# Starting the experts behind the gate products, with expert 0 weighted one pass later and the second bias added as a column

**Profiler page.** How to read it: one execution, slowest core, us unless ns; L and a number is a source line. 1 busy time by engine, 2 the same in 40 slices (tenths; PEclk the granted TensorE clock), 3 DMA queues, 4 the chain that set the end, 5 groups by cost and what they waited for, 6 DMA issues and landing times.

```text
span 1715.8 us, 32136 instructions
## 1 busy us (share of the span) xinstructions
PE 1417.6 (83%) x10708; PEld 921.1 (54%) x10708; DVE 1242.0 (72%) x2568; ACT 998.4 (58%) x1812; POOL 447.7 (26%) x751
## 2 busy tenths in 40 slices
PE   3699998699994764699899999994599999599994
PEld 2355554477773321456565655673355554467773
DVE  3688884677778577777878787753578885667777
ACT  2266667288883672346556545552166667388883
POOL 4122222000001113345555544623122223100000
PEclk8599999699997965899999988997599999789998
DMA  5211110022201245122132212212211110022100
GB/s 145 90 47 45 46 47 3 9 91 74 73 25 42 60 114 124 42 60 63 37 82 64 67 34 58 76 32 86 101 45 45 45 47 8 2 99 74 73 25 25
DMA packets 63686, 99.67 MB, mean 58 GB/s; under 512 B 20011, under 2 KB 43507, under 8 KB 61494
## 3 DMA queue, kind: packets, MB, share of 16 engines
q1 hardware_dynamic: 53910, 80.42, 15.1%
q0 software_dynamic: 8192, 16.79, 3.8%
q10 hardware_dynamic: 1456, 0.80, 0.2%
HBM read 73.39 MB, written 10.69 MB: 49 GB/s over the span
## 4 chain that ended last, share of the span: by engine, by line
PE 60%; DVE 11%; ACT 9%; issue 6%; DMA 6%; DVEq 3%; SPq 3%; ACTq 1%; POOL 1%; POOLq 0%
PE twin L977 10%; PE twin L967 7%; PE twin L824 6%; PE twin L1140 5%; PE twin L802 5%; PE twin L769 4%; ACT arena L1207 4%; DMA ffn<-arena 3%; DVEq L1812 2%; PE twin L1168 2%; PE twin L1156 2%; PE twin L1121 2%; ACT experts L1282 2%; PE twin L1184 2%; PE twin L776 1%
## 5 line engine op out<-in xcount | busy, mean ns | idle before, releaser
L1207 ACT ACTIVATE arena<-twin 128x1024 f32<-128x1024 f32 x288 | 293.8, 1024 | 171.2 <-PE twin L802 169.4
L747 POOL DMA_INDIRECT arena<-kv_rows,IDX x256 | 251.8, 984 | 312.0 <-PE twin L1187 151.9
L1478 DVE TENSOR_REDUCE arena<-twin 128x8 f32<-128x1024 f32 (+1 forms) x160 | 195.3, 1225 | 76.7 <-PE twin L769 42.2
L1527 DVE TENSOR_TENSOR experts<-arena,experts 128x512 fp32r<-128x512 f32 x256 | 171.6, 689 | 71.1 <-ACT experts L1282 71.1
L1280 ACT ACTIVATE arena<-twin,bias 128x512 f32<-128x512 f32 x256 | 185.6, 725 | 46.1 <-PE twin L967 46.0
L967 PE MATMUL twin<-experts,experts 128*128 128x512 f32 x768 | 196.3, 402 | 7.7 <-ACT experts L1282 5.7
L769 PE MATMUL twin<-ffn,ffn 64*128 64x128 f32 (+3 forms) x1152 | 155.2, 352 | 49.9 <-DMA arena<-arena 27.4
L1468 DVE TENSOR_REDUCE arena<-twin 128x2 f32<-128x1024 f32 x128 | 153.0, 1222 | 51.2 <-PE twin L769 47.7
L1282 ACT ACTIVATE experts<-twin,bias 128x512 fp32r<-128x512 f32 x256 | 186.9, 730 | 0.0
L977 PE MATMUL twin<-experts,experts 128*128 128x512 f32 x768 | 182.3, 389 | 0.0
L708 POOL TENSOR_SCALAR_AFFINE_SELECT arena<-arena 128x256 f32<-128x256 f32 x256 | 99.6, 407 | 306.8 <-ACT arena L1207 306.8
(11 more groups left out here) (259 smaller groups left out, 2225.0 us busy)
## 6 DMA issues: line engine op xcount, KB each, us to landing
arena<-wt_rows SPq DMA_DIRECT2D x16, 1024.0 KB, 4.8
arena<-in_L_ffn_w SPq DMA_DIRECT2D x32, 256.0 KB, 5.2
ffn<-q_rows SPq DMA_DIRECT2D x64, 128.0 KB
ffn<-k_rows SPq DMA_DIRECT2D x64, 128.0 KB
XT<-idx_rows SPq DMA_DIRECT2D x16, 512.0 KB, 3.9
q_rows<-ffn SPq DMA_DIRECT2D x8, 512.0 KB, 4.9
k_rows<-ffn SPq DMA_DIRECT2D x4, 1024.0 KB, 9.2
arena<-HN SPq DMA_DIRECT2D x32, 128.0 KB, 2.4
```

The lines of the kernel that those rows point to most:

```text
L747: pool.indirect_dma_start(G[d % GR][:, g, :], None, kv_rows, bass.IndirectOffsetOnAxis(ap=IDX[:, q, k * GB + g:k * GB + g + 1], axis=0))\
L1207: act.activation(PT[(UNITS * buf + u) % PT_RING].rearrange("p s n -> p (s n)"), twin[2 * u % S_RING][:, :], ACT.Exp, scale=float(HD) ** -0 ...
L1478: dve.tensor_reduce(to, scores.rearrange("p (s t k) -> p s t k", s=2, t=to.shape[2]), AX_X, ALU.max).then_inc(max_done, 1)
L1527: dve.tensor_tensor(H1R[tb % 2][1][:, f, :], H1[tb % 2][:, f, :], H1R[tb % 2][0][:, f, :].bitcast(F32), ALU.subtract)\
```

**Old kernel.**

| what | us |
|---|---|
| median of 3 runs (lowest to highest) | 1721.19 (1714.81 to 1726.53) |
| the profiled execution's own time | 1717.98 |
| its span | 1715.8 |
| TensorE (PE) busy | 1417.6 |
| VectorE (DVE) busy | 1242.0 |
| ScalarE (ACT) busy | 998.4 |
| first part: last gate product ends, first expert product starts | 326.4, 346.1 |
| second part: the same | 1487.3, 1507.1 |

**Task.**

```
def _L0_ffn_ref(x, ...):            # H=16 heads, E=8 experts, K=2
    ...
    h = layernorm(x + o, g1, b1)
    probs = softmax(h @ wg)
    topv, topi = top_k(probs, K)
    topv = topv / topv.sum(-1)
    w = (topv[..., None] * one_hot(topi, E)).sum(-2)
    h1 = gelu(einsum('bsd,edf->ebsf', h, w1) + bb1[:, None, None, :])
    y = einsum('ebsf,efd->ebsd', h1, w2) + bb2[:, None, None, :]
    moe = einsum('ebsd,bse->bsd', y, w)
    return layernorm(h + moe, g2, b2)
x = x + 0.5 * ffn(layernorm(x)); x = x + attn(layernorm(x)); x = x + 0.5 * ffn(layernorm(x))
```

**Modification.** The experts' products start behind the gate products. The routing is split in two: softmax and the top-8 values stay ahead of the passes (`dve_gate`), the indices and the weights (`dve_routed`) go between blocks 0 and 1 of pass 0. The weights are transposed with two transposes of 128 x 64, in pass 0 after the second product of block 0. Pass 0 writes its results to `ACC` with no weight; pass 1 multiplies `ACC` by expert 0's weight (`WB0`, a buffer of its own) before it adds its own. The second bias is a column (`bias2`) added in the instruction that applies the weight, so the four `bb2` products and their copies are gone. Passes 0 and 1 are unrolled, and the loop runs over passes 2 to 5. The gain and bias of `HN` go into pass 0, four tiles of each behind each block. The biases are loaded with five DMAs in place of one for `bb1` and one for `bb2`.

```diff
@@ sp_ffn @@
-            sp.wait_ge(wt_ready, NG * (c + 1))
-            sp.dma_start(wt_rows, WT).then_inc(wt_stored, 16)
-            sp.wait_ge(wt_stored, 16 * (c + 1))
-            for e in range(2):
-                sp_weights(sp, c, e, e)
+            sp.wait_ge(wt_ready, c + 1)
+            for h in range(2):
+                sp.dma_start(wt_rows[:, h * L:(h + 1) * L].rearrange("e (t p) -> t e p", p=P), WT[:, h, :]).then_inc(wt_stored, 16)
+            sp.wait_ge(wt_stored, 32 * (c + 1))
+            sp.dma_start(WB0, wt_rows[0:1].rearrange("a t -> (a t)").partition_broadcast(P)).then_inc(wb0_loaded, 16)
+            sp_weights(sp, c, 1, 1)
@@ sp_sel_loads @@
-            sp.dma_start(bb1[:, :, :], ffn["bb1"].rearrange("e (f p) -> p e f", p=P), allow_slow_non_contiguous=True).then_inc(bb1_loaded, 16)
+            for f in range(FC):
+                sp.dma_start(biases[:, :, f], ffn["bb1"][:, f * P:(f + 1) * P].rearrange("e p -> p e"), allow_slow_non_contiguous=True).then_inc(bb1_loaded, 16)
+            sp.dma_start(biases[:, :, FC], ffn["bb2"].rearrange("e p -> p e"), allow_slow_non_contiguous=True).then_inc(bb1_loaded, 16)
@@ pe_ffn @@
-                m = pe.matmul(bank[4][:, t * E:(t + 1) * E], XT[:, t * P:(t + 1) * P], wg[:, :], start=True, stop=True)
+                m = pe.matmul(bank[6][:, t * E:(t + 1) * E], XT[:, t * P:(t + 1) * P], wg[:, :], start=True, stop=True)
             m.then_inc(gate_done, 1)
-            pe.wait_ge(w8_ready, c + 1)
-            for gq in range(NG):
-                for t in range(4):
-                    m = pe.transpose(bank[gq][0:E, t * P:(t + 1) * P], W8[:, 4 * gq + t, :], ident)
-                m.then_inc(w8_turned, 1)
-            for gq in range(NG):
-                pe.wait_ge(wt_ready, NG * c + gq + 1)
-                pe.matmul(bank[4 + gq][:, :], bb2[:, :], WT[:, gq * BANK:(gq + 1) * BANK], start=True, stop=True).then_inc(b2_done, 1)
-            pe.wait_ge(acc0_ready, NG * (c + 1))
             pe.wait_ge(xr2_ready, NG * (c + 1))
             run_experts(pe, pe_expert, c)
@@ run_experts @@
-            with eng.Fori(0, E // 2 - 1) as i:
+            for k in range(2):
+                expert(eng, c, k, k, 0, False)
+            with eng.Fori(1, E // 2 - 1) as i:
@@ pe_expert, behind the second product @@
                     m.then_inc(y_done, 1)
+                    if isinstance(e, int) and e == 0 and tb == 1:
+                        pe.wait_ge(w8_ready, c + 1)
+                        for h in range(2):
+                            m = pe.transpose(bank[7][0:P // 2, h * P:(h + 1) * P],
+                                             W8[:, h * TB:(h + 1) * TB, :].rearrange("p t e -> p (t e)"), ident)
+                        m.then_inc(w8_turned, 1)
@@ act_ffn @@
-            for gq in range(NG):
-                act.wait_ge(w8_turned, NG * c + gq + 1)
-                act.activation(WT[:, gq * BANK:(gq + 1) * BANK], bank[gq][0:E, :], ACT.Copy).then_inc(wt_ready, 1)
-            for gq in range(NG):
-                act.wait_ge(b2_done, NG * c + gq + 1)
-                act.activation(ACC[:, gq * BANK:(gq + 1) * BANK], bank[4 + gq][:, :], ACT.Copy).then_inc(acc0_ready, 1)
             run_experts(act, act_expert, c)
@@ act_expert @@
+                if isinstance(e, int) and e == 0 and tb == 1:
+                    act.wait_ge(w8_turned, c + 1)
+                    act.activation(WT.rearrange("p h t -> p (h t)"), bank[7][0:P // 2, 0:2 * P], ACT.Copy).then_inc(wt_ready, 1)
@@ dve_expert @@
+                if isinstance(e, int) and e == 0 and tb == 0:
+                    dve_routed(dve, c)
                 if tb >= 1:
                     t, k = slice((tb - 1) * BANK, tb * BANK), (tb - 1) % 2
+                    bias2 = bias1[buf][:, FC:FC + 1]
+                    if isinstance(e, int) and e == 0:
+                        g = slice(4 * (tb - 1), 4 * tb)
+                        dve.tensor_tensor(HN[:, g, :], HN[:, g, :], gains[:, 0, :].unsqueeze(1).broadcast_to([P, 4, D]), ALU.mult)
+                        dve.wait_ge(y_done, Y0 + u)
+                        dve.tensor_scalar(ACC[:, t], bank[4 + k][:, :], bias2, None, ALU.add).then_inc(acc_done, 1)
+                        dve.drain()
+                        dve.tensor_tensor(HN[:, g, :], HN[:, g, :], gains[:, 1, :].unsqueeze(1).broadcast_to([P, 4, D]), ALU.add)
+                        if tb == 2:
+                            dve_split(dve, c, e + 1, 1 - buf, visit + buf)
+                        continue
+                    if isinstance(e, int) and e == 1:
+                        if tb == 1:
+                            dve.drain()
+                            dve.wait_ge(wb0_loaded, 16 * (c + 1))
+                        dve.tensor_tensor(ACC[:, t], ACC[:, t], WB0[:, t], ALU.mult)
                     ...
-                    dve.tensor_tensor(YW[k], bank[4 + k][:, :], WB[buf][:, t], ALU.mult).then_inc(acc_done, 1)
+                    dve.scalar_tensor_tensor(YW[k], bank[4 + k][:, :], bias2, WB[buf][:, t], ALU.add, ALU.mult).then_inc(acc_done, 1)
@@ dve_ffn @@
-            (gate, softmax, top-8 values, indices, weights: the lines of dve_gate and dve_routed below)
-            dve.wait_ge(acc0_ready, NG * (c + 1))
-            for k, op in ((0, ALU.mult), (1, ALU.add)):
-                dve.drain()
-                for g in range(NG):
-                    dve.tensor_tensor(HN[:, 4 * g:4 * g + 4, :], HN[:, 4 * g:4 * g + 4, :],
-                                      gains[:, k, :].unsqueeze(1).broadcast_to([P, 4, D]), op)
+            dve_gate(dve, c)
             run_experts(dve, dve_expert, c)
+        def dve_gate(dve, c):
+            dve.wait_ge(gate_done, c + 1)
+            ...
+            for t in range(NT):
+                dve.max(top8[:, t, :], pr[:, t, :])
+            dve.drain()
+        def dve_routed(dve, c):
+            for t in range(NT):
+                dve.max_index(idx8[:, t, :], top8[:, t, :], pr[:, t, :])
+            ...
+            dve.tensor_tensor(W8[:, :, :], oh[:, 0, :, :], per_tile(2), ALU.mult).then_inc(w8_ready, 1)
```

More of the change, by code:

```diff
@@ L284, in build @@
         gain_col = sb("gain_col", [P, 2])
-        bb1 = sb("bb1", [P, E, FC])
-        bb2 = sb("bb2", [E, D])
-        bias1 = [sb(f"bias1_{i}", [P, FC]) for i in range(2)]
+        biases = sb("biases", [P, E, FC + 1])
+        bias1 = [sb(f"bias1_{i}", [P, FC + 1]) for i in range(2)]
         WKV = sb("WKV", [P, 2 * DR + DC])
@@ L339, in build @@
         W2R = [[view("experts", (FC, D), F32R) for part in range(2)] for i in range(2)]
-        WT = view("experts", (TOK,), rows=E)
+        WT = view("experts", (2, P), rows=P // 2)
+        WB0 = view("experts", (TOK,))
         WB = [view("experts", (TOK,)) for i in range(2)]
@@ L427, in build @@
         o_done, gate_done, lg_ready, eg_ready, w8_ready = (sem(n) for n in ("o_done", "gate_done", "lg_ready", "eg_ready", "w8_ready"))
-        w8_turned, wt_ready, b2_done, acc0_ready = (sem(n) for n in ("w8_turned", "wt_ready", "b2_done", "acc0_ready"))
+        w8_turned, wt_ready, wb0_loaded = (sem(n) for n in ("w8_turned", "wt_ready", "wb0_loaded"))
         a_done, gelu_done, y_done, acc_done = (sem(n) for n in ("a_done", "gelu_done", "y_done", "acc_done"))
@@ L553, in sp_sel_loads @@
         def sp_sel_loads(sp):
-            sp.wait_ge(w_loaded, 16 * 10)
+            sp.wait_ge(w_loaded, 16 * 9)
             for dst, src in ((WKV[:, 0:DR], attn["W_kr"]), (WKV[:, DR:DR + HALF], attn["W_kr"][:, HALF:]),
@@ L1254, in act_ffn @@
             act_turn(act, n_turn + 1)
-            act.wait_ge(bb1_loaded, 16)
-            act.wait_ge(w_loaded, 16 * 10)
+            act.wait_ge(bb1_loaded, 16 * (FC + 1))
+            act.wait_ge(w_loaded, 16 * 9)
             gain, bias = gain_col[:, 0:1], gain_col[:, 1:2]
@@ L1263, in act_ffn @@
             act.activation(lg[:, :, :], lg[:, :, :], ACT.Exp).then_inc(eg_ready, 1)
-            for gq in range(NG):
-                act.wait_ge(w8_turned, NG * c + gq + 1)
-                act.activation(WT[:, gq * BANK:(gq + 1) * BANK], bank[gq][0:E, :], ACT.Copy).then_inc(wt_ready, 1)
-            for gq in range(NG):
-                act.wait_ge(b2_done, NG * c + gq + 1)
-                act.activation(ACC[:, gq * BANK:(gq + 1) * BANK], bank[4 + gq][:, :], ACT.Copy).then_inc(acc0_ready, 1)
             run_experts(act, act_expert, c)
         def act_expert(act, c, e, buf, visit, last):
-            act.activation(bias1[buf][:, :], bb1[:, :, :].rearrange("p e f -> p (e f)")[:, bass.ds(e * FC, FC)], ACT.Copy)
+            n = FC + 1
+            act.activation(bias1[buf][:, :], biases[:, :, :].rearrange("p e f -> p (e f)")[:, bass.ds(e * n, n)], ACT.Copy)
             act.drain()
@@ L1528, in dve_expert @@
                            .then_inc(hr2_done, 1)
+                if isinstance(e, int) and e == 0 and tb == 0:
+                    dve_routed(dve, c)
                 if tb >= 1:
                     t, k = slice((tb - 1) * BANK, tb * BANK), (tb - 1) % 2
```

(50 more changed lines are left out.)

**Estimate beforehand.** TensorE was taken to limit the passes and to wait in the gaps between. Per part 19.8 - 5.5 - 1 = 13.3 us gained, 26.6 in two; 1721.2 - 26.6 + 2 = 1697 us, range 1687 to 1708.

**Outcome.** Change in run time: -1.7%.

| what | before | after |
|---|---|---|
| median of 4 runs each, us | 1718.07 | 1689.01 |
| lowest to highest, us | 1714.81 to 1726.53 | 1684.48 to 1690.62 |
| ratio, 95% interval | | 0.9827 (0.9804 to 0.9850) |

The kernel became 29 us faster.

A forecast was written before the change was run, and what follows sets the result against it.

The forecast's parts named there:

- This gap: Between gate products and first expert product in each feed-forward part: the whole 19.8 us of TensorE waiting leaves the path.
- Pass 0 grows by 5.5 us: Pass 0 of each part: 25.2 us of VectorE work behind about 4 us gives 30 us, against about 24.7 before.
- a start of 4 us: Start of pass 0: about 4 us in which the first GELUs have still to come, ahead of VectorE's work.
- Pass 1's extra VectorE work fits its slack: Pass 1 of each part: it gains 4 x 0.64 us of VectorE work, which its slack takes in.
- The half clock (1.2 GHz) grows and costs 1 us: First pass of each part: about 4 us at half clock grows without bias products ahead, costing 1 us more.
- the rival outcome: Stalls keep TensorE at half clock through pass 0 and half of pass 1: 1739 us; slower by over 1% given 0.03.
- The five bias loads cost up to 2 us at the start: Kernel start: one bias load of 0.42 us issue becomes five ahead of the first spill, up to 2 us lost.

**Why the prediction was right, and which terms were off.**

The kernel ended 29.1 us faster (1718.07 to 1689.01 us, ratio 0.9827, 0.9804 to 0.9850); 24.2 us had been forecast. The main cause is as forecast: in each of the two feed-forward parts, TensorE no longer waits from the gate products to the first expert product. This gap was 19.8 us, and the trace after shows none.

- **What the gap was made of.** The prediction took it as one piece. It holds two: work that need not stand ahead of the experts (the routing on VectorE), and work that the change removes (four products of the second bias, their copies, and 14 of 16 transposes). With the routing and the weights' transposes put back ahead of the experts, and all else as in the changed kernel, the kernel took 1703.3 us (ratio 0.9926, 0.9902 to 0.9949) and the gap was 8.4 us. So both pay. By the time of the whole kernel, the order of the work is worth 14.3 us and the removed work 12.6 us (against 1715.8 us for the kernel before). By the stages of the traces, the order is worth 6.3 us a part (8.4 us of gap, less 2.1 us by which pass 0 is shorter) and the removed work 10.1 us (11.4 us of gap, less 1.3 us by which passes 0 and 1 are longer). The two readings differ by stages outside the gap and the passes, so which of the two shares is larger is not shown.
- **Pass 0 grows by 5.5 us: it grew by 3.0 us.** The prediction added up VectorE's work in pass 0 (25.2 us) behind a start of 4 us, which makes 29.2 us, and put the pass at 30 us; it was 27.55 us (24.58 before). The step that failed is taking the sum of VectorE's work for the length of the pass. VectorE was busy for 23.83 of the 27.55 us, and its last pieces, the addition of the last block and three of the operations on `HN`, ran while TensorE was already at the first products of pass 1. With all eight operations on `HN` moved to passes 6 and 7, pass 0 fell by only 0.6 us. What made it longer were single waits of TensorE for a result of VectorE: 1.9 us at the transposes of the weights (a wait of 1.59 us, and the transposes), which the prediction had named but not priced apart, and 0.6 us ahead of the last second product, which needs the last low parts. The other 0.4 us are mostly at the start of the pass, where the first GELU comes 3.0 us after the first product and came 2.7 us after it before. Moving the operations on `HN` took away the 0.6 us; with the transposes of the weights one block later as well, the pass fell by another 1.7 us, to 25.23 us.
- **Pass 1's extra VectorE work fits its slack: it cost 0.5 us.** Pass 1 went from 22.80 to 23.33 us. A pass has about 5 us of slack on VectorE as a sum, but 0.46 us of the 0.53 us lie between the second product of the third block and the next pass, where the last second product now waits 0.19 us for the last low parts. Taking the operations on `HN` away from pass 0 did not mend it, and a pass 6 that was given 2.7 us of VectorE work grew by 0.4 us too. Which piece of VectorE's work delays the low parts was not tested by itself.
- **The half clock (1.2 GHz) grows and costs 1 us: it did not cost that.** The granted clock over pass 0 is 0.92 before and after, and it rises 4.0 to 4.5 us into the pass in both. In the kernel with the routing put back it rose about 3 us into the pass, behind 8 us of nearly idle TensorE, and there too the first second product started 8.59 us into the pass, as after the change. So the rival outcome, half clock through pass 0 and into pass 1 and 1739 us, did not come. The Trainium skill, page "TensorE: Matmul & The Clock Gate", section "What's actually happening", says that the gate's default is throttled and that activity releases it; the rise some microseconds into the dense expert products agrees. The transposes and bias products of the kernel before, on which TensorE was busy for nearly all of 11 us, stayed at 0.50. 1.6 us were lost elsewhere: the gate products of the second part ran at 0.50 throughout, 7.00 us, where the kernel before had part of them at full clock, 5.37 us. Two other kernels with the same gate products took 5.39 us, so this is not put down to the change.
- **The five bias loads cost up to 2 us at the start: not borne out.** The five loads put off the first spill by 1.0 us, and the gate products of the first part did start 1.7 us later (321.1 against 319.4 us). But with the loads moved behind the first attention they started at 321.4 us, and in three more kernels with the loads at the start at 321.1, 322.0 and 326.0 us. Where the 1.7 us come from stays open.

In sum 39.6 us from two gaps, less 7.0 us in passes 0 and 1, less 1.7 and 1.6 us that the experiments do not tie to the change, is 29.3 us. The forecast gain was 4.9 us too small: passes 0 and 1 and the clock together cost 3.5 us a part where 6.5 us had been put down, and the 1.6 us of the gate products went the other way. The time came out 8 us below the forecast, near the lower end of the range; 3.1 of these are the kernel before, whose median had been 1721.2 us when the forecast was made.

**What to carry to other kernels.**

Ask of a serial gap what in it must be done at all before asking where it can go: here the work that was folded away (a bias added in the operation that scales) paid as well as the reordering did, 12.6 and 14.3 us. When work is moved into a pass that another engine limits, do not add its duration to the pass: look for the waits that it puts on the limiting engine, here TensorE's 1.6 us for the transposes, and put the consumer where its input is long ready. An earlier stage can start microseconds earlier or later from one kernel's profile to the next (321.1 to 326.0 us here, for the same code), so a small effect is read from the length of its own stage, and then held against the time of the whole kernel, which here divided the gain otherwise.

**What the runs showed of the hardware.**

TensorE was busy for 4.00 of 4.00 us at half clock in the kernel before. Windows over the bias products, whose contraction has 8 rows, and the first expert products:

```profile
1500.00:1504.00 4.00, 4.00 (x6) 1.58 (x5) 0.00 (x0) 1.19 (x2) 0.00 (x0) 0.50 0.37 76
...
1508.00:1510.00 2.00, 2.00 (x6) 1.52 (x6) 1.93 (x4) 1.77 (x4) 0.00 (x0) 0.50 0.96 345
1510.00:1512.00 2.00, 2.00 (x8) 1.56 (x7) 2.00 (x5) 2.00 (x4) 0.00 (x0) 0.73 0.04 12
```

From 1495.4 us on it was busy with transposes and bias products but for 1.0 us ahead of the experts, and the clock rose only at about 1511 us, 4 us into the expert products. In the kernel with the routing put back it had only 0.3 us of transposes in front of them after 8 us of idleness, and the clock rose 3 us into them. So the clock came no sooner behind 11 us of narrow work than behind 8 us of idleness.

The first GELU followed the first product by 3.0 us after the change (1474.53 to 1477.54 us). It holds one table load:

```profile
1475.62 0.19 ACT L1270 ACTIVATE bias<-biases 128x5 f32<-128x5 f32 x1
...
1476.24 1.28 ACT L1277 ACT_TABLE_LOAD   x1 [0.42 <-PE twin L963]
1477.54 0.69 ACT L1277 ACTIVATE arena<-twin,bias 128x512 f32<-128x512 f32 x1
```

The Trainium skill, page "ScalarE: Activation LUTs", section "What ACT_TABLE_LOAD costs", gives about 1283 ns for the load, and the trace agrees with 1283 ns. It adds a drain of about 1380 ns, 2.66 us in all for a switch. Here the GELU starts 1.30 us after the load does, and 1.73 us after the instruction ahead of the load ended (at 1475.81 us), so the whole of such a drain does not show.
